# Fetching expert tokens by indirect DMA and adding results by accumulating DMA, in place of one-hot products

## The chip, the cores and the metric

The kernel runs on one core of one Trainium2 chip. The metric is device time in microseconds, the median of several runs of the whole kernel. The core's engines work side by side and meet only at semaphores: TensorE (PE, matrix products; PEld is its weight load), VectorE (DVE), ScalarE (ACT), GpSimd (POOL) and SyncE (SP, which here only issues DMAs).

## The reference, cut to what matters

The input x has 16 batch rows of 256 tokens of 128 channels. Three steps are added to it: an expert layer at half weight, a linear recurrence with two projections, and the same expert layer again.

```
x = x + 0.5 * ffn(layernorm(x), gate_w, w1, w2)
x = x + attn(layernorm(x), W_in, b_in, log_A, B_vec, C, D)
x = x + 0.5 * ffn(layernorm(x), gate_w, w1, w2)

ffn:  probs = softmax(x @ gate_w)                       # 8 experts
      top_p, top_idx = top_k(probs over tokens, 64)     # each expert picks 64 of 256 tokens of a batch row
      xin = x[top_idx]                                  # gather
      y = gelu(xin @ w1[e]) @ w2[e] * top_p             # 128 -> 512 -> 128, gelu with erf
      out = zeros.at[top_idx].add(y)                    # scatter, a token can have several experts
attn: u = x @ W_in + b_in;  h_t = A * h_{t-1} + B * u_t, A = -exp(log_A)
      out = h @ C + x * D                               # D has one number a channel
```

## The kernel before

Four batch rows make a group; there are four groups, and two expert layers, so eight phases (0 to 3 the first layer, 4 to 7 the second). In a phase each of the 8 experts has 4 x 64 = 256 slots. A unit is one phase and one expert: 64 units in all, numbered n = 8 x phase + expert. Most products run in fp16 with every operand split into a high and a low part (three products instead of one).

For each group: `ffn_stats` and `ffn_norm` (VectorE), `ffn_rstd` and `xn_low` (GpSimd) make the normed rows `xn` as high and low parts in SBUF; `xn_turn` and `scores` (TensorE) give the gate. Phases are ranked two at a time: `a_round` (VectorE) finds the 8 largest eight times, `topk_double`, `turn_topk` and `topk_spread` put indices `idx_s` and weights `top_s` on 128 partitions.

Tokens reach their slots by products. `build` (VectorE) compares an iota row with the indices and makes four one-hot tiles a batch row; `turn_onehot` (TensorE) turns them, `turned_copy` (ScalarE) brings them to SBUF, `gather` multiplies them with the high and low parts of the rows into two PSUM banks, and `xin_copy` (ScalarE) with `low_copy` (VectorE, in phases 0, 3, 5 and 7) writes `xin`. A phase's first `up` waits for all its four batch rows.

A unit is `up` (24 instructions with `w1s`, of which 12 in each half), two `gelu` on 512 elements, `high` (ScalarE, or VectorE for 15 units) and `h_parts` (VectorE) for the two parts of the hidden values, and `down`. For a pair of units `y_copy`, `turn_y` and `y_weigh` give weighted rows `yf`, `y_high_copy` and `y_low` (GpSimd) split them into `ys`, and when a phase's four pairs are there `scatter_in_turn` multiplies them with the one-hot tiles of a batch row; `o_copy` and `x_update` (GpSimd) add the sums to `x`, which stays in SBUF throughout. In the last phase four banks are used and VectorE adds. SP stores each group of `x` when it is done.

The recurrence has eight steps a (two batch rows each): `att_stats`, `att_norm`, `att_turn`, `att_in_proj`, `bt_make`, `att_scan`, `att_out_proj`, `att_add`; x times D is done by `att_skip` on GpSimd.

The order on every engine is written out by hand as a list of calls. Each engine works its list in order, and a call begins with its semaphore waits, so that a late call holds all that is listed behind it. The weights are scaled to powers of two at the start (`squares`, `w_sum`, `weight_scale`, `w1_parts`, `w2_scale`, `w2_cast` and GpSimd's low parts).

Of the kernel before, what the change touches and what calls it, by code (L numbers as in the profile page):

```python
# [33 lines left out]
def macaron_kernel(nc, x_d, w_in_d, b_in_d, log_a_d, b_vec_d, c_d, d_d, gate_d, w1_d, w2_d, out_d):  # L34
# [4 lines left out]

    B, T, C = x_d.shape  # L40
    E, _, H = w1_d.shape
    P = 128
# [9 lines left out]
    SLOTS = GB * CAP  # L52
    UNITS = NPH * E
    ROUNDS = CAP // 8
    BUFS = 4
    assert C == P and SLOTS == 256 and 2 * CAP == P and HC == 4 and NG == 4 and TH == 2 and E == 8
# [5 lines left out]
    Y_SCALE = 2.0 ** -15  # L62
# [5 lines left out]
    DVE_HIGH = {0: (1, 4, 7), 2: (2, 6), 4: (2, 6), 6: (1, 3, 5, 7), 7: (1, 3, 5, 7)}  # L68
    DVE_LOW_COPY = (0, 3, 5, 7)

    def on_dve(n):
        return n % E in DVE_HIGH.get(n // E, ())

    def act_highs(n):

        return sum(not on_dve(m) for m in range(n + 1))

    def low_copies(p):

        return GB * sum(k < p for k in DVE_LOW_COPY)  # L80

    ctx = ExitStack()
    with ctx:
# [9 lines left out]
        hf = w1f[:, :, :].rearrange("p e h -> p (e h)").rearrange("p (u s) -> p u s", u=BUFS)  # L93
# [6 lines left out]
        d_row = sb("d_row", [P, C])  # L100
        b_in = sb("b_in", [P, 1])
# [8 lines left out]
        iota = sb("iota", [P, T], FP16)  # L110
        half_neg = sb("half_neg", [P, CT])
        amax = sb("amax", [P, 2 * PAIRS + 1])
# [18 lines left out]
        xn = sb("xn", [P, NG, 2, GT, C], FP16)  # L131
        xt = sb("xt", [P, 2, CT, 2, P], FP16)
        za = sb("za", [P, CT, C])
        zd = sb("zd", [P, CT, C])
        zt = sb("zt", [P, CT * P])
# [16 lines left out]
        idx_s = sb("idx_s", [P, NG, PAIRS, GB])  # L152
        top_s = sb("top_s", [P, NG, PAIRS, GB])

        xo = sb("xo", [P, GB, TH, C])
        onehot = sb("onehot", [P, 3, GB, PAIRS, T], FP16)
        onehot_t = sb("onehot_t", [P, 2, TH, PAIRS * P], FP16)
        xin = sb("xin", [P, 2, 2, E, GB, CAP], FP16)
        hs = sb("hs", [P, BUFS, 2, HC * SLOTS], FP16)
        yt = sb("yt", [P, GB, 2, CAP])  # L160
        yf = sb("yf", [P, 2, GB, C])
        ys = sb("ys", [P, 2, GB, PAIRS, C], FP16)

        ps = ctx.enter_context(nc.psum_tensor("ps", [P, 8, 512], FP32))
        ATT, Y, TURN, GA, GB_BANK = 3, 4, 5, 6, 7
        att_ps, turn_ps, y_ps = ps[:, ATT, :], ps[:, TURN, :], ps[:, Y, :]
        FINAL_BANKS = [GA, GB_BANK, ATT, 0]
        gate_sum, w_sums = ps[:, 0, 0:1], (ps[:, 1, 0:1], ps[:, 2, 0:1])
# [70 lines left out]
        def _(pool):  # L242
# [163 lines left out]
        def _(act):  # L406
# [1884 lines left out]
```

## Time and profile before

| What | us |
|---|---|
| median of 3 runs (lowest, highest) | 406.81 (406.51, 408.02) |
| profiled execution, whole | 409.87 |
| its span, first to last instruction | 408.1 |
| TensorE / weight load busy | 320.6 / 259.3 |
| VectorE, ScalarE, GpSimd busy | 319.4, 296.2, 163.2 |
| mean granted TensorE clock | 0.961 |
| DMAs issued on GpSimd's queue | none |

Busy time is a share of the span; an engine with 80% can still be what everything waits for in one stretch and idle in another. In a group's row the number behind the bar is its busy time, then the mean of one instruction, then the idle time of the engine just before these instructions and who ended it. A time "to landing" is counted from the issue of a DMA to the arrival of its last byte.

### The profile page before, as it was taken

To read this page: it belongs to the slowest core of one execution; us is meant where nothing else is said; L and a number is where in the kernel's file an instruction comes from. 1 tells how busy PE (TensorE), PEld (TensorE's weight loads), DVE (VectorE), ACT (ScalarE), POOL (GpSimd) and SP (SyncE) were. 2 spreads that over 40 slices of the span, in tenths; PEclk is the share of its full clock that TensorE was granted. 3 is DMA by queue.
4 is the path that set the end of the run, shared out by engine and by line. 5 is a ranking of instruction groups with operands and counts; after the bars stand their busy time and mean duration, and the time that the engine had idled before them with its cause. 6 is when DMAs were issued, how large, how long until landed. Compare 5 with 4: busy or idle time off the path is not lost.

```text
span 408.1 us, 8032 instructions
## 1 busy us (share of the span) xinstructions
PE 320.6 (79%) x3022; PEld 259.3 (64%) x3022; DVE 319.4 (78%) x865; ACT 296.2 (73%) x412; POOL 163.2 (40%) x141
## 2 busy tenths in 40 slices
PE   0420685789599789999968698998987687999995
PEld 0420443568487567779857565787876474888974
DVE  5779459956989999998688899989978890688553
ACT  1559469499886779878975269896997339988741
POOL 4508007620628535874223575442533530013151
PEclk9999999699899999999989779999999969999999
DMA  7930000000000000000000000000000101000011
GB/s 237 312 88 0 0 2 3 0 2 2 0 2 0 2 2 2 0 2 2 2 2 2 0 2 1 2 2 2 0 2 2 51 2 51 2 2 2 2 51 53
DMA packets 11494, 9.10 MB, mean 22 GB/s; under 512 B 832, under 2 KB 9408, under 8 KB 11456
## 3 DMA queue, kind: packets, MB, share of 16 engines
q1 hardware_dynamic: 11456, 8.59, 7.2%
q8 instruction: 24, 0.39, 0.4%
q14 instruction: 14, 0.11, 0.1%
HBM read 6.49 MB, written 2.10 MB: 21 GB/s over the span
## 4 chain that ended last, share of the span: by engine, by line
PE 38%; DVE 35%; ACT 13%; issue 7%; POOL 4%; DMA 1%; DVEq 0%; SPq 0%; ACTq 0%
PE ps L1668 12%; PE ps L1652 8%; PE ps L1686 7%; DVE onehot L1129 5%; DVE hs L1151 4%; PE ps L1634 4%; DVE zf L993 4%; DVE hseq L1042 3%; ACT w1f L463 3%; ACT hs L471 3%; DVE stats L982 2%; PE ps L1677 2%; DVE idx L1092 2%; PE ps L1623 2%; DVE za L993 2%
## 5 line engine op out<-in xcount | busy, mean ns | idle before, releaser
L1652 PE MATMUL ps<-xin,w1s 128*128 128x256 f16 x768 | 104.0, 275 | 6.9 <-ACT w1f L463 4.6
L1668 PE MATMUL ps<-hs,w2s 128*128 128x256 f16 x768 | 103.5, 278 | 7.0 <-DVE hs L1151 4.0
L1151 DVE SCALAR_TENSOR_TENSOR hs<-w1f,h_scale,hs 128x1024 f16<-128x1024 f32 x64 | 86.3, 1349 | 27.8 <-ACT hs L471 23.9
L463 ACT ACTIVATE w1f<-ps,gelu_scale 128x512 f32<-128x512 f32 x128 | 86.5, 694 | 9.1 <-PE ps L1652 8.4
L280 POOL TENSOR_TENSOR ys<-yf,ys 128x512 f16<-128x512 f32 x31 | 45.4, 1464 | 109.1 <-ACT ys L483 109.1
L1652 PEld LDWEIGHTS ps<-xin,w1s 128*128 128x128 f16 x768 | 73.4, 98 | 22.3 <-ACT w1f L463 7.3
L1668 PEld LDWEIGHTS ps<-hs,w2s 128*128 128x128 f16 x768 | 75.2, 100 | 19.2 <-DVE hs L1151 4.9
L471 ACT ACTIVATE hs<-w1f,h_scale 128x1024 f16<-128x1024 f32 x49 | 56.7, 1157 | 2.1 <-PE ps L1668 1.5
L1686 PE MATMUL ps<-ys,onehot 128*128 128x128 f16 x512 | 39.4, 240 | 8.1 <-ACT xo L490 6.1
L1686 PEld LDWEIGHTS ps<-ys,onehot 128*128 128x128 f16 x512 | 34.8, 109 | 12.2 <-ACT xo L490 9.8
L1634 PE MATMUL ps<-onehot_t,xn 128*128 128x512 f16 x128 | 35.5, 402 | 6.4 <-DVE xin L1137 2.6
L1129 DVE TENSOR_SCALAR onehot<-iota,idx_s 128x256 f16<-128x256 f16 x128 | 40.4, 383 | 0.1
L286 POOL TENSOR_TENSOR x<-x,xo 128x256 f32<-128x256 f32 x28 | 25.7, 919 | 34.7 <-ACT xo L490 34.5
L445 ACT COPY onehot_t<-ps 128x1024 f16<-128x1024 f16 x32 | 32.7, 1021 | 8.5 <-PE ps L1623 8.2
L256 POOL TENSOR_TENSOR rstd<-var_eps,half_neg 128x4 f32<-128x4 f32 x16 | 19.6, 1225 | 45.9 <-DVE var_eps L989 45.9
L1159 DVE TENSOR_TENSOR yf<-ps,top_s 128x512 f32<-128x512 f32 x32 | 22.0, 687 | 13.8 <-PE ps L1677 8.5
L490 ACT ACTIVATE xo<-ps,out_scale 128x256 f32<-128x256 f32 x28 | 13.3, 473 | 24.6 <-PE ps L1686 24.4
L483 ACT CAST ys<-yf 128x512 f16<-128x512 f32 x32 | 19.9, 621 | 14.0 <-DVE yf L1159 12.6
L262 POOL TENSOR_TENSOR xn<-zf,xn 128x512 f16<-128x512 f32 x16 | 20.5, 1279 | 21.6 <-DVE xn L1016 21.6
L1623 PE MATMUL ps<-ident,onehot 128*128 128x128 f16 x256 | 22.1, 236 | 6.7 <-DVE onehot L1129 3.3
L1623 PEld LDWEIGHTS ps<-ident,onehot 128*128 128x128 f16 x256 | 18.1, 107 | 13.8 <-DVE onehot L1129 7.5
L477 ACT COPY yt<-ps 128x512 f32<-128x512 f32 x32 | 18.7, 585 | 10.6 <-PE ps L1668 8.1
(111 smaller groups left out, 466.7 us busy)
## 6 DMA issues: line engine op xcount, KB each, us to landing
w1f<-in_L_ffn_w_dram SPq DMA_DIRECT2D x2, 1024.0 KB, 9.7
x<-in_L_attn_x_dram SPq DMA_DIRECT2D x3, 512.0 KB, 7.2
out_dram<-x SPq DMA_DIRECT2D x3, 512.0 KB, 3.2
x<-in_L_attn_x_dram SPq DMA_DIRECT2D x2, 256.0 KB, 3.4
out_dram<-x SPq DMA_DIRECT2D x2, 256.0 KB, 2.4
w_in<-in_L_attn_W_in_dram SPq DMA_DIRECT2D x1, 64.0 KB, 4.1
c_mat<-in_L_attn_C_dram SPq DMA_DIRECT2D x1, 64.0 KB, 3.0
d_row<-in_L_attn_D_dram SPq DMA_DIRECT2D x1, 64.0 KB, 3.4
```

What stands on the lines that cost most here:

```text
L280: nc.gpsimd.tensor_tensor(lo, yf[:, yp % 2, :, :], hi, ALU.subtract).then_inc(y_split, 1)
L286: nc.gpsimd.tensor_tensor(x[:, lo:lo + TH, :], x[:, lo:lo + TH, :], xo[:, b, :, :], ALU.add).then_inc(x_updated, 1)
L445: nc.scalar.copy(onehot_t[:, sb_ % 2, :, :].rearrange("p h s -> p (h s)"), ps[:, bank, :].bitcast(FP16)).then_inc(turned_copied, 1)
L463: nc.scalar.activation(hf[:, n % BUFS, j * 512:(j + 1) * 512], ps[:, (2 * n + j) % 3, :], ACT.Gelu, scale=gelu_scale[:, :]).then_inc(gelu_ ...
L471: nc.scalar.activation(hs[:, n % BUFS, 0, :], hf[:, n % BUFS, :], ACT.Copy, scale=h_scale[:, :]).then_inc(h_high, 1)
L1129: last = nc.vector.tensor_scalar(onehot[:, p % 3, b, q, :], iota[:, :], idx_s[:, p % NG, q, b:b + 1], None, ALU.is_equal)
L1151: nc.vector.scalar_tensor_tensor(hs[:, u, 1, :], hf[:, u, :], h_scale[:, :], hs[:, u, 0, :], ALU.mult, ALU.subtract).then_inc(h_low, 1)
L1623: last = nc.tensor.transpose(dst[:, h, q, :], onehot[:, p % 3, b, q, h * P:(h + 1) * P], ident16[:, :])
L1634: last = nc.tensor.matmul(ps[:, bank + part, :], xn[:, p % NG, part, b * TH + h, :], onehot_t[:, sb_ % 2, h, :], start=(h == 0), stop=(h = ...
L1652: last = nc.tensor.matmul(ps[:, (2 * n + j) % 3, m * SLOTS:(m + 1) * SLOTS], w1s[:, a, e, k4 * P:(k4 + 1) * P], xin[:, p % 2, b, e, :, :]. ...
L1668: last = nc.tensor.matmul(dst, w2s[:, a, e, k4, :], hs[:, n % BUFS, b, k4 * SLOTS:(k4 + 1) * SLOTS], start=(k4 == 0 and k == 0), stop=(k4 ...
L1686: last = nc.tensor.matmul(ps[:, bank, h * C:(h + 1) * C], onehot[:, p % 3, b, q, h * P:(h + 1) * P], ys[:, part, b, q, :], start=(h == 0 a ...
```

## The change

The one-hot tiles, their turns, the gather products, the scatter products and the additions on GpSimd are gone. In their place:

- SP copies x once into a DRAM tensor `mid` (2 MB), and writes the normed rows of each phase (high and low part side by side, 512 bytes a token) into a DRAM tensor `rows`.
- For each unit `fetch` (GpSimd) issues two indirect DMAs of 128 rows each into a ring of eight units; `turn_in` (TensorE) turns the rows of two units into one bank, and `xin_copy` (ScalarE) copies it. A unit's `up` now waits only for its own tokens.
- The weighted rows `yf` (three buffers of a pair) are added in fp32 by `add_rows` (GpSimd): for each unit two accumulating indirect DMAs of 128 rows into `mid` (first layer) or the output (second layer). Rows of different units can be the same, so each waits for the one of the same half before it.
- `x_read` (SP) brings finished rows back for the recurrence, `x_write` stores them to the output, on which the second layer adds.

Besides, Gelu runs once on 1024 elements, `high` is always on ScalarE, the weights' low parts move from GpSimd to VectorE, x times D becomes a product with a diagonal matrix in `att_out_proj`, the final factor moves into `y_copy`, and all lists of calls are written anew.

```diff
-            def build(sb_):
-                    last = nc.vector.tensor_scalar(onehot[:, p % 3, b, q, :], iota[:, :],
-                                                   idx_s[:, p % NG, q, b:b + 1], None, ALU.is_equal)
...
-                        last = nc.tensor.matmul(ps[:, bank + part, :], xn[:, p % NG, part, b * TH + h, :], onehot_t[:, sb_ % 2, h, :],
...
+            def fetch(n):
+                p, e = divmod(n, E)
+                pool.wait_ge(placed, phases_placed(p))
+                pool.wait_ge(rows_out[p], 2 * 16)
+                if n >= RING:
+                    pool.wait_ge(in_turned, TURN_OF[n - RING] + 1)
+                for h in range(HALVES):
+                    nc.gpsimd.indirect_dma_start(out=fetched[:, n % RING, h, :], out_offset=None, in_=rows_d[p],
+                                                 in_offset=bass.IndirectOffsetOnAxis(ap=places[:, p % NG, h, e:e + 1], axis=0)
+                                                 ).then_inc(tokens_in[n % RING], 16)
+            def add_rows(n, h):
+                p, e = divmod(n, E)
+                pool.wait_ge(y_weighed, n // 2 + 1)
+                pool.wait_ge(homed, phases_placed(p))
+                if n > 0:
+                    pool.wait_ge(added[h], 16 * n)
+                else:
+                    pool.wait_ge(mid_in, 16)
+                if p >= NG and e == 0:
+                    pool.wait_ge(x_out[2 * (p % NG) + h], 16)
+                nc.gpsimd.indirect_dma_start(out=sums_d[p // NG],
+                                             out_offset=bass.IndirectOffsetOnAxis(ap=homes[:, p % NG, h, e:e + 1], axis=0),
+                                             in_=yf[:, n // 2 % 3, h, n % 2, :], in_offset=None, compute_op=ALU.add
+                                             ).then_inc(added[h], 16)
...
+            def turn_in(k):
+                for n in TURNS[k]:
+                    hold(tokens_in[n % RING], 2 * 16 * (n // RING + 1))
+                hold(in_copied, asked["in"])
+                for i, n in enumerate(TURNS[k]):
+                    for part in range(2):
+                        for h in range(HALVES):
+                            last = nc.tensor.transpose(dst[:, i, part, h * P:(h + 1) * P],
+                                                       fetched[:, n % RING, h, part * C:(part + 1) * C], ident16[:, :])
...
             def y_weigh(yp):
+                if yp >= 3:
+                    for h in range(HALVES):
+                        dve.wait_ge(added[h], 16 * (2 * (yp - 3) + 2))
...
+                    nc.tensor.matmul(dst, hseq[:, rows], c_mat[:, :], start=True, stop=False)
+                    last = nc.tensor.matmul(dst, zt[:, a % 2, rows], d_mat[:, :], start=False, stop=True)
...
+            sp.dma_start(mid_d, x_d.rearrange("b t c -> (b t) c")).then_inc(mid_in, 16)
```

How the lists move is seen best on GpSimd. Before, around the first units (`rstd` is the power of the norms, `xn`, `w1s` and `w2s` are low parts), its list reads:

```order
L262 TENSOR_TENSOR xn<-zf,xn 128x512 [waits xn_high] x2
L300 TENSOR_TENSOR w1s<-w1f,w1s 128x512 [waits w1_high] x8
L256 TENSOR_TENSOR rstd<-var_eps,half_neg 128x4 [waits ln_var]
L291 TENSOR_TENSOR w2s<-w2f,w2s 128x512 [waits w2_high]
L291 TENSOR_TENSOR w2s<-w2f,w2s 128x512
```

Now (`fetched<-rows` is a fetch, `mid<-yf` an addition into DRAM) the same place reads, from phase 0's last fetches to the first additions:

```order
L341 DMA fetched<-rows0,places 128x256 [waits rows_out0,placed]
L341 DMA fetched<-rows0,places 128x256
L327 TENSOR_TENSOR xn<-zf,xn 128x4x128 [waits xn_high]
L341 DMA fetched<-rows1,places 128x256 [waits in_turned,rows_out1,placed]
L341 DMA fetched<-rows1,places 128x256
L321 TENSOR_TENSOR rstd<-var_eps,half_neg 128x4 [waits ln_var]
L356 DMA mid<-yf,homes 4096x128 [waits mid_in,homed,y_weighed] x2
L341 DMA fetched<-rows1,places 128x256 [waits in_turned,rows_out1,placed]
...
L356 DMA mid<-yf,homes 4096x128 [waits added0,homed,y_weighed]
L356 DMA mid<-yf,homes 4096x128 [waits added1,homed,y_weighed]
```

The norms' work now stands in one queue with fetches and additions, and each addition waits for the one of its half before it.

At the end, GpSimd's list before held the last low parts of results (`ys`) and the last additions to x:

```order
L286 TENSOR_TENSOR x<-x,xo 128x256 [waits o_copied]
L280 TENSOR_TENSOR ys<-yf,ys 128x4x128 [waits y_high] x3
L286 TENSOR_TENSOR x<-x,xo 128x256 [waits o_copied] x4
L280 TENSOR_TENSOR ys<-yf,ys 128x4x128 [waits y_high] x4
L286 TENSOR_TENSOR x<-x,xo 128x256 [waits o_copied] x4
L280 TENSOR_TENSOR ys<-yf,ys 128x4x128 [waits y_high] x3
```

Now it ends with the last fetches and, behind them, the additions of units 56 to 63 in pairs (the last two rows below come seven times):

```order
L341 DMA fetched<-rows7,places 128x256 [waits in_turned,rows_out7,placed]
L341 DMA fetched<-rows7,places 128x256
L356 DMA out_dram<-yf,homes 4096x128 [waits added0,x_out6,homed,y_weighed]
L356 DMA out_dram<-yf,homes 4096x128 [waits added1,x_out7,homed,y_weighed]
L356 DMA out_dram<-yf,homes 4096x128 [waits added0,homed,y_weighed]
L356 DMA out_dram<-yf,homes 4096x128 [waits added1,homed,y_weighed]
```

Such stretches, in which an addition has only that of the other half between itself and the one it waits for, hold 16 of the 63 steps from one unit's additions to the next.

On TensorE the way from the ranking to the first unit before, with one-hot turns (`onehot`), gathers (`onehot_t,xn`) and the first `up` (`xin,w1s`):

```order
L1610 MATMUL ps<-ident,top 128x64
L1611 MATMUL ps<-ident,idx 128x64
L1623 MATMUL ps<-ident,onehot 128x128 x16
L1634 MATMUL ps<-onehot_t,xn 128x512 x4
L1741 MATMUL ps<-amax,ones 128x1 x4
L1623 MATMUL ps<-ident,onehot 128x128 x8
L1634 MATMUL ps<-onehot_t,xn 128x512 x4
...
L1634 MATMUL ps<-onehot_t,xn 128x512 x8
L1652 MATMUL ps<-xin,w1s 128x256 x12
```

Now four turns of fetched rows stand there:

```order
L1608 MATMUL ps<-ident,top 128x64
L1609 MATMUL ps<-ident,idx 128x64
L1623 MATMUL ps<-ident,fetched 128x128 x4
L1641 MATMUL ps<-xin,w1s 128x256 x12
L1623 MATMUL ps<-ident,fetched 128x128 x4
```

A unit's tokens are turned just ahead of it, and no product of another batch row stands between.

## Rows read from the trace of the kernel before

**Rows 1.** The page's first part: busy time of each engine.

```profile
PE 320.6 (79%) x3022; PEld 259.3 (64%) x3022; DVE 319.4 (78%) x865; ACT 296.2 (73%) x412; POOL 163.2 (40%) x141
```

**Rows 2.** Busy time by stretch: us, busy (instructions) by engine, clock, DMA, GB/s.

```profile
0.00:41.00 41.00, 8.50 (x93) 7.60 (x93) 30.02 (x130) 23.32 (x33) 19.14 (x26) 1.00 0.54 159
41.00:58.00 17.00, 11.99 (x59) 7.09 (x60) 7.26 (x30) 8.13 (x11) 0.00 (x0) 1.00 0.00 1
58.00:390.00 332.00, 287.54 (x2724) 233.69 (x2722) 275.13 (x699) 259.61 (x361) 138.28 (x110) 0.95 0.02 5
```

**Rows 3.** The start in order of time: start us, us, engine, line.

```profile
36.77 1.19 DVE L1101 COPY top<-top 64x128 f32<-64x128 f32 x1
40.53 0.17 DVE L1120 COPY idx_s<-ps 64x16 f32<-64x16 f32 x1
...
57.74 1.47 PE L1652 MATMUL ps<-xin,w1s 128*128 128x256 f16 x12 [0.99 <-DVE xin L1137]
73.80 1.28 DVE L1151 SCALAR_TENSOR_TENSOR hs<-w1f,h_scale,hs 128x1024 f16<-128x1024 f32 x1
```

**Rows 4.** Groups by line: out<-in xcount, then busy us, mean ns, idle before.

```profile
L471 ACT ACTIVATE hs<-w1f,h_scale 128x1024 f16<-128x1024 f32 x49 | 56.7, 1157 | 2.1 <-PE ps L1668 1.5
...
L280 POOL TENSOR_TENSOR ys<-yf,ys 128x512 f16<-128x512 f32 x31 | 45.4, 1464 | 109.1 <-ACT ys L483 109.1
...
L1129 DVE TENSOR_SCALAR onehot<-iota,idx_s 128x256 f16<-128x256 f16 x128 | 40.4, 383 | 0.1
...
L1686 PE MATMUL ps<-ys,onehot 128*128 128x128 f16 x512 | 39.4, 240 | 8.1 <-ACT xo L490 6.1 <-POOL ys L280 1.5
...
L1634 PE MATMUL ps<-onehot_t,xn 128*128 128x512 f16 x128 | 35.5, 402 | 6.4 <-DVE xin L1137 2.6 <-ACT onehot_t L445 1.8 <-ACT xin L456 1.7
...
L445 ACT COPY onehot_t<-ps 128x1024 f16<-128x1024 f16 x32 | 32.7, 1021 | 8.5 <-PE ps L1623 8.2
...
L993 DVE TENSOR_SCALAR zf<-x,mv,rstd 128x128 f32<-128x128 f32 x64 | 22.1, 407 | 1.9 <-POOL rstd L256 1.8
...
L483 ACT CAST ys<-yf 128x512 f16<-128x512 f32 x32 | 19.9, 621 | 14.0 <-DVE yf L1159 12.6 <-PE ps L1686 1.2
...
L256 POOL TENSOR_TENSOR rstd<-var_eps,half_neg 128x4 f32<-128x4 f32 x16 | 19.6, 1225 | 45.9 <-DVE var_eps L989 45.9
...
L490 ACT ACTIVATE xo<-ps,out_scale 128x256 f32<-128x256 f32 x28 | 13.3, 473 | 24.6 <-PE ps L1686 24.4
...
L993 DVE TENSOR_SCALAR za<-x,mv_a,rstd_a 128x128 f32<-128x128 f32 x32 | 9.3, 353 | 0.5 <-POOL rstd_a L266 0.3 <-DVE idx_s L1120 0.2
...
L1733 PE MATMUL ps<-c_mat,hseq 128*128 128x128 f32 x64 | 8.8, 281 | 2.0 <-DVE hseq L1042 1.1 <-ACT bt L430 0.8
```

**Rows 5.** Single lines of GpSimd: duration in ns, min/median/max.

```profile
L256 POOL TENSOR_TENSOR rstd<-var_eps,half_neg x16: 1006/1017/1992, 5.6 to 291.3; 128x4 f32<-128x4 f32 x16
L266 POOL TENSOR_TENSOR rstd_a<-var_eps_a,half_neg x8: 1012/1043/2004, 128.2 to 249.5; 128x4 f32<-128x4 f32 x8
L262 POOL TENSOR_TENSOR xn<-zf,xn x16: 1150/1156/2130, 9.6 to 296.1; 128x512 f16<-128x512 f32 x16
```

**Rows 6.** SP's last issue of the start, in order of time.

```profile
23.44 0.44 SPq L231 DMA_DIRECT2D log_a<-in_L_attn_log_A_dram  x1
```

**Rows 7.** The page's parts 2 and 6: GB/s by slice, and landing.

```profile
GB/s 237 312 88 0 0 2 3 0 2 2 0 2 0 2 2 2 0 2 2 2 2 2 0 2 1 2 2 2 0 2 2 51 2 51 2 2 2 2 51 53
...
out_dram<-x SPq DMA_DIRECT2D x2, 256.0 KB, 2.4
w_in<-in_L_attn_W_in_dram SPq DMA_DIRECT2D x1, 64.0 KB, 4.1
```

**Rows 8.** VectorE's builds and GpSimd beside them, in order of time.

```profile
58.31 0.87 DVE L1129 TENSOR_SCALAR onehot<-iota,idx_s 128x256 f16<-128x256 f16 x4
...
65.98 3.63 DVE L1129 TENSOR_SCALAR onehot<-iota,idx_s 128x256 f16<-128x256 f16 x4
66.14 1.16 POOL L262 TENSOR_TENSOR xn<-zf,xn 128x512 f16<-128x512 f32 x1 [1.27 <-DVE xn L1016]
```

More of the change, by code:

```diff
@@ L61, in macaron_kernel, with casts, wide, split_units @@
     H_SCALE = 2.0 ** -4
-    Y_SCALE = 2.0 ** -15
     EXP_BITS = 0x7F800000
     ROUTED = [(0, 1), (2, 3), (4, 5), (6, 7)]
[L68 to L80, printed above, removed]
+    SINGLES = 2
+    TURNS = [(n,) for n in range(SINGLES)] + [(n, n + 1) for n in range(SINGLES, UNITS, 2)]
+    TURN_OF = {n: k for k, units in enumerate(TURNS) for n in units}
+    WIDE = {}
+    ACT_HIGH = (0, 1, 2, 3)
+    def casts(c):
+        return sum((k in ACT_HIGH) == (c in ACT_HIGH) for k in range(c + 1))
+    def wide(n):
+        return n % E // 2 in WIDE.get(n // E, ())
+    def split_units(n):
+        return sum(not wide(m) for m in range(n + 1))
+    def routing_of(p):
+        return [k for k, phases in enumerate(ROUTED) if p in phases][0]
+    def phases_placed(p):
+        r = routing_of(p)
+        return sum(len(phases) for phases in ROUTED[:r]) + ROUTED[r].index(p) + 1
     ctx = ExitStack()
@@ new lines, in _ @@
+            high(3)
+            gelu(4)
+            high(4)
+            gelu(5)
+            xin_copy(4)
+            high(5)
+            y_copy(1)
+            xt_copy(4)
+            gelu(6)
+            gelu(7)
+            high(6)
+            xin_copy(5)
+            high(7)
+            xt_copy(5)
+            y_copy(2)
+            gelu(8)
+            xt_copy(6)
+            high(8)
+            gelu(9)
+            high(9)
+            y_copy(3)
+            xt_copy(7)
+            softmax_exp(1)
@@ new lines, in of_parity @@
+                def of_parity(k, par):
+                    lo = k * RW + g * GB * E
+                    return turn_ps[par * CAP:(par + 1) * CAP, lo:lo + GB * E].rearrange("p (h o e) -> p h o e", h=HALVES, o=2)[:, :, par, :]
+                for par in range(2):
+                    rows = slice(par * CAP, (par + 1) * CAP)
+                    nc.vector.tensor_copy(weights[rows, p % NG, :, :], of_parity(1, par))
+                    last = nc.vector.tensor_copy(places[rows, p % NG, :, :], of_parity(0, par))
@@ L1229, in _ @@
[L1229 to L1232 removed]
+            topk_spread(1)
+            w1_low(1)
+            w2_low(0)
+            w1_low(2)
+            w2_low(1)
+            w1_low(3)
+            w2_low(2)
             ffn_stats(4)
[L1234 removed]
+            w2_low(3)
+            h_parts(0)
             ffn_stats(5)
[L1236 removed]
+            h_parts(1)
             ffn_norm(4)
[L1238 removed]
+            xn_high_part(4)
@@ L1627, in gather @@
[L1627 to L1637 removed]
+                asked["topk"] += len(ROUTED[r])
```

2095 lines of the change are left out of this document (951 added, 1144 removed).

## The prediction

> **What bounds the kernel now.** I read the page's first part, then the busy times by stretch, then the start of the program in order of time, the groups by line, and last what concerns GpSimd and DMAs: its own lines, SP's issues, landing times. No engine is the bound over the whole span: TensorE, VectorE and ScalarE are busy 320.6, 319.4 and 296.2 of 408.1 us, GpSimd 163.2 [rows 1]. Two parts can be told apart [rows 2]: 58 us before the experts run at pace, in which TensorE is busy 20 us, and a body from 58 to 390 us in which it is busy 287.5 of 332 us, 87%. In the first part the reader is to see a chain: the ranking ends on VectorE, the indices are copied out by 40.7 us, the first product of an expert starts only at 57.7, and the first low part of a hidden value at 73.8, since VectorE has builds of one-hot rows and norms before it [rows 3].
>
> The profiled execution took 409.87 us beside a span of 408.1: 1.8 us lie around it. It is 0.7% above the median of 406.81. I sum against the span, add 1.8 and take 0.7% off.
>
> **What is taken away.** On TensorE the gather products (35.5 us) and the scatter products (39.4) go; 256 turns of one-hot rows become 256 turns of fetched rows of the same shape; D as a matrix doubles the 64 instructions of the last attention product, +8.8. TensorE falls to 320.6 - 35.5 - 39.4 + 8.8 = 254.5. VectorE loses the builds, 40.4, and gains the eight low parts of weights at 1.28 each, +10. ScalarE loses the one-hot copies (32.7), the high parts of results (19.9) and the copies of sums (13.3) and gains 33 copies of fetched tokens at the same 1.02 (+33.7) and 15 high parts at 1.157 (+17.4) [rows 3, 4]. So each of the three has about 255 to 290 us left. If they bounded it: first product at 46.5 (below), 254.5 - 8.5 = 246 us of TensorE at the same 87% = 284, and 8 us of tail (copy, turn and weighing at some 0.6 each, two additions in line at 3.0 each), together 339 us.
>
> **What is added.** GpSimd gets 256 DMAs that it issues itself: for each of 64 units (phase, expert) two fetches of 128 rows and two accumulating DMAs of 128 rows. No row of before shows an indirect DMA or any DMA on that queue, so its cost g on GpSimd is bounded. From below: SP issues a small DMA in 0.44 us [rows 6], 113 us for 256. From above: GpSimd's costliest kind of instruction, 512 elements a partition, means 1.46 us with its stretched cases [rows 4], 375 us. Nothing excludes either, and below nothing it can't be, as instructions are added. The nearest row is GpSimd's shortest work of its own programs, the power on 4 elements a partition: 1.017 us, median [rows 5], with cases of twice that where VectorE is in the way. I take 1.1, a little over that median: 256 x 1.1 = 282 us. The Trainium skill ("DMA: Bandwidth & Descriptors", the section "Latency and other measured facts") puts the first byte of a DMA of GpSimd at about 1 us, for its emission; taken as g that is 256 us, which no row here shows.
>
> GpSimd keeps 16 + 8 powers and 16 low parts of norms. Of these 12, 8 and 12 come after the first fetch: 12 x 1.017 + 8 x 1.043 + 12 x 1.156 = 34 us [rows 5]. So a unit takes 4 x 1.1 + 0.5 = 4.9 us of GpSimd and 246 / 64 = 3.8 us of TensorE: GpSimd, now idle 60%, becomes the engine that sets the pace.
>
> **When it can start.** The first fetch waits for the indices, today at 40.7 [rows 3]. Eight small instructions of the second weight scale and one 1.28 us low part come ahead of it on VectorE (+2.5), half of the index copies go (-0.5) and the doubling of the ranking, whose first copy took 1.19 us beside GpSimd's weight work, shrinks as that work leaves GpSimd (-1): about 42 us. It also waits for phase 0's rows in DRAM. SP writes them behind a new copy of x in DRAM, 2 MB read and 2 MB written. SP's queue is busy until 23.9 [rows 6]; at the 312 GB/s of the busiest slice 4.2 MB are 13.4 us, and two stores of 256 KB at 2.4 [rows 7] end near 42 too. At half that rate it would be 55; I keep 42. From there: two fetches 2.2, flight 1.9, turns 0.6, copy 1.0: first product near 47.7 instead of 57.7 (46.5 for a fast g). The first low part of a hidden value then follows about 54 instead of 73.8.
>
> **What GpSimd waits for.** (a) Each accumulating DMA waits until the one of the same half before it has landed. A 256 KB store lands 2.4 us after its issue, of which some 0.5 is the issue: flight 1.9 [rows 7]. Where two fetches stand between, they and the other half's DMA (3.3 us) cover it. In 16 of 63 steps nothing stands between but the other half: each costs 1.1 + 1.9 - 2.2 = 0.8, together 13 us. (Upper end, the slowest 64 KB load: 4.1 to landing, 2.6 a step, 41 us.) (b) At three later rankings the fetches of the next phases wait behind VectorE; from ranking to indices it was 3.9 us at the start [rows 3]: 3 x 4 = 12 us. (c) The last DMA's flight and the end: 3 us, in place of today's stores of the output.
>
> Sum: 42 + 282 + 34 + 13 + 12 + 3 = 386 us of span; with g open it is 121 + 240 g. Plus 1.8, minus 0.7%: **384 us**, 5.5% under the median. The gain is the earlier start (some 10 us) and a pace of 4.9 us a unit where today's body takes 332 / 64 = 5.2. Fetching rows is not itself quicker than the products: one-hot work of 75 us on TensorE is swapped for 282 on an engine that had room for 245.
>
> **The rivals.** (1) GpSimd's DMA is cheap and the three other engines bound it: g under 0.9, where 121 + 240 g meets 339. For it: SP's 0.44. Against: SP's issue has no program that reads 128 indices. Time 339 to 350 of span.
>
> (2) The slower one: GpSimd's DMA costs over 1.19 us, the point where 121 + 240 g passes 407. The place is its queue, in order, in which norms, fetches and additions stand behind each other; once it is late, y buffers fill (three pairs), VectorE holds at the weighing, and the other engines idle. At 1.46 the span is 472. For it: the power's mean is 1.225 against its median of 1.017 [rows 4, 5]. Against: that stretch needs VectorE in the way.
>
> (3) The two engines' shared access decides. One build of four one-hot rows takes 0.87 us alone and 3.63 beside GpSimd's tensor work, of which one started at 66.14 [rows 8]: one engine is held while the other works. The Trainium skill ("SBUF — State Buffer", "SBUF: two separate sides") says that GpSimd cannot write descriptors while VectorE runs an instruction of two ports, so that its DMAs seem blocked; by that rule the forecast would have each such instruction added, and the trace agrees that there is a lock, though not for descriptors. If GpSimd stands still during the norms' scaling, 48 of 64 instructions of one kind (16.6 us) and all of the other (9.3) [rows 4], it is 386 + 26 = 412: not faster.
>
> (4) The change doesn't do what it says: additions are a chain over landings, not a stream. If landing takes the 4.1 us of the slowest 64 KB load, counted from an issue of 0.44, and 0.7 more for GpSimd's longer issue, the chain of one half, 64 x 4.8 with no fetch hiding it, is 307 us; with the start, the 34 us and the 12 it is 395, and slower than before from 5.0 a step on.
>
> **Chances.** Forecast 0.42, with its own range of 361 to 409 (g 1.0 to 1.2); (1) 0.20; (2) 0.24; (3) 0.08; (4) 0.06. A measurement of this kernel tells 0.5% from no change, 404.8 to 408.8. Faster: four fifths of the forecast, (1), and a little of (4): 0.57. Same: 0.05. Slower: the rest, 0.38. The range for 8 in 10 reaches from the floor of the other engines to g = 1.33: 340 to 440 us.
>
> **What would show it.** In the profile after, GpSimd's DMAs one behind the other for most of the span from 42 us on, about 1.1 us apart in the runs of fetches; the chain of waits led by GpSimd and its DMAs; TensorE's turns waiting for fetched rows; first product near 48; about 3 us from an addition to the next of its half where nothing stands between; TensorE busy near 255. The forecast is wrong if fetches stand 0.9 us apart or closer (then TensorE leads again) or 1.2 and more (slower than before), or if the first fetch waits past 45 us for the rows in DRAM.

## The result, and the profile after

The changed kernel takes 523.62 us (median of 4 runs, 522.46 to 525.81) beside 407.34 for the kernel before on the same chip: 1.286 times as long, with an interval of 1.281 to 1.292. The prediction was 384, with a range to 440. It was wrong, and on the wrong side; the second rival came true, further out than its 472.

The page of the kernel after, first part and chain of waits, against [rows 1]:

```profile
PE 311.2 (60%) x2434; PEld 248.0 (47%) x2434; DVE 263.8 (51%) x718; ACT 247.8 (47%) x268; POOL 401.4 (77%) x306
...
POOL 51%; issue 29%; DMA 7%; SPq 4%; PE 3%; DVE 3%; ACT 1%; POOLq 1%; DVEq 0%; ACTq 0%
POOL fetched L341 18%; POOL mid L356 15%; POOL out_dram L356 13%; DMA out_dram<-yf,homes 3%; SPq L267 2%; DMA rows<-xn 2%; POOL xn L327 2%; POOL rstd L321 2%; DMA mid<-yf,homes 2%; POOL rstd_a L331 1%; PE ps L1663 1%; DMA fetched<-rows,places 1%; DVE hs L1181 1%; DVE yf L1191 1%; DVE zf L1024 1%
```

GpSimd is now the longest-busy engine, where it had been the shortest, and half of the chain is its own work. Another 29% is "issue": time in which the engine on the chain waits for nothing that the profile shows. GpSimd's groups by line, after (busy, mean ns, then the idle time ahead and who ended it), which answer to [rows 4, 5]:

```profile
L341 POOL DMA_INDIRECT fetched<-rows,places x128 | 136.4, 1066 | 59.3 <-issue 35.5
...
L356 POOL DMA_INDIRECT out_dram<-yf,homes x64 | 109.4, 1709 | 24.1 <-issue 19.6
...
L356 POOL DMA_INDIRECT mid<-yf,homes x64 | 106.5, 1665 | 20.1 <-issue 17.5
```

A fetch is busy for 1.07 us, an addition for 1.69 (216 us / 128), and each stands behind some 0.3 us of "issue", 72.6 us in all (35.5 + 19.6 + 17.5). The timeline of GpSimd in the middle of the program (start, duration, in brackets the idle time ahead) shows the repeating unit:

```profile
180.12 0.99 POOL L341 DMA_INDIRECT fetched<-rows,places  x1 [0.19 <-issue]
181.42 0.97 POOL L341 DMA_INDIRECT fetched<-rows,places  x1 [0.30 <-issue]
182.70 1.62 POOL L356 DMA_INDIRECT mid<-yf,homes  x1 [0.30 <-issue]
184.62 1.59 POOL L356 DMA_INDIRECT mid<-yf,homes  x1 [0.30 <-issue]
186.52 1.01 POOL L341 DMA_INDIRECT fetched<-rows,places  x1 [0.30 <-issue]
187.84 0.98 POOL L341 DMA_INDIRECT fetched<-rows,places  x1 [0.30 <-issue]
188.84 1.05 POOL L331 TENSOR_TENSOR rstd_a<-var_eps_a,half_neg 128x4 f32<-128x4 f32 x1
190.08 1.70 POOL L356 DMA_INDIRECT mid<-yf,homes  x1 [0.19 <-issue]
```

From 180.12 to 186.52 one unit's worth of DMAs passes, two fetches and two additions: 6.4 us, where the forecast had 4.4. Nothing there waits for data. The others wait for GpSimd; the longest sums of the waits after:

```profile
ACT xin L640 <- PE ps L1623: 100.6, 25, 15.3
...
PE ps L1623 <- DMA fetched<-rows,places: 93.5, 24, 13.5
DVE hs L1181 <- ACT hs L658: 68.4, 22, 20.0
ACT hf L651 <- PE ps L1641: 63.3, 33, 4.5
```

In the order of the work: TensorE's turns wait 93.5 us for fetched rows, ScalarE's copies (`xin`) wait for the turns, its Gelu (`hf`) for the products of `up`, and VectorE's low parts (`hs`) for ScalarE.

### The profile page after: what moved, and what is told of

Read it like the earlier page. It is cut to its first block, busy times and chain, and to the rows that moved or that the text cites. A ratio compares the mean times of both kernels' runs of the same rounds, so it can differ in the third digit from the quotient of the medians.

```text
span 522.3 us, 6956 instructions
## 1 busy us (share of the span) xinstructions
PE 311.2 (60%) x2434; PEld 248.0 (47%) x2434; DVE 263.8 (51%) x718; ACT 247.8 (47%) x268; POOL 401.4 (77%) x306
## 3 DMA queue, kind: packets, MB, share of 16 engines
q0 software_dynamic: 22528, 16.79, 23.7%
## 4 chain that ended last, share of the span: by engine, by line
POOL 51%; issue 29%; DMA 7%; SPq 4%; PE 3%; DVE 3%; ACT 1%; POOLq 1%; DVEq 0%; ACTq 0%
POOL fetched L341 18%; POOL mid L356 15%; POOL out_dram L356 13%; DMA out_dram<-yf,homes 3%; SPq L267 2%; DMA rows<-xn 2%; POOL xn L327 2%; POOL rstd L321 2%; DMA mid<-yf,homes 2%; POOL rstd_a L331 1%; PE ps L1663 1%; DMA fetched<-rows,places 1%; DVE hs L1181 1%; DVE yf L1191 1%; DVE zf L1024 1%
## 5 line engine op out<-in xcount | busy, mean ns | idle before, releaser
L341 POOL DMA_INDIRECT fetched<-rows,places x128 | 136.4, 1066 | 59.3 <-issue 35.5
L356 POOL DMA_INDIRECT out_dram<-yf,homes x64 | 109.4, 1709 | 24.1 <-issue 19.6
L1641 PE MATMUL ps<-xin,w1s 128*128 128x256 f16 x768 | 121.4, 313 | 9.5 <-ACT xin L640 9.5
L356 POOL DMA_INDIRECT mid<-yf,homes x64 | 106.5, 1665 | 20.1 <-issue 17.5
L1181 DVE SCALAR_TENSOR_TENSOR hs<-hf,h_scale,hs 128x1024 f16<-128x1024 f32 x64 | 85.3, 1336 | 69.1 <-ACT hs L658 68.4
L651 ACT ACTIVATE hf<-ps,gelu_scale 128x1024 f32<-128x1024 f32 x64 | 71.0, 1110 | 63.6 <-PE ps L1641 63.3
L1641 PEld LDWEIGHTS ps<-xin,w1s 128*128 128x128 f16 x768 | 84.6, 112 | 32.2 <-ACT xin L640 13.4
L1623 PE MATMUL ps<-ident,fetched 128*128 128x128 f16 x256 | 26.9, 267 | 93.5 <-DMA fetched<-rows,places 93.5
L640 ACT COPY xin<-ps 128x1024 f16<-128x1024 f16 (+1 forms) x33 | 32.5, 985 | 100.6 <-PE ps L1623 100.6
L658 ACT ACTIVATE hs<-hf,h_scale 128x1024 f16<-128x1024 f32 x64 | 73.4, 1148 | 1.1
L1024 DVE TENSOR_SCALAR zf<-x,mv,rstd 128x128 f32<-128x128 f32 x64 | 24.8, 459 | 18.4 <-POOL rstd L321 9.6
L1673 PE MATMUL ps<-ident,yt 128*128 128x128 f32 x128 | 22.4, 302 | 6.5 <-ACT yt L665 5.6
```

The source lines that it names most:

```text
L341: nc.gpsimd.indirect_dma_start(out=fetched[:, n % RING, h, :], out_offset=None, in_=rows_d[p], in_offset=bass.IndirectOffsetOnAxis(ap=plac ...
L356: nc.gpsimd.indirect_dma_start(out=sums_d[p // NG], out_offset=bass.IndirectOffsetOnAxis(ap=homes[:, p % NG, h, e:e + 1], axis=0), in_=yf[ ...
L640: nc.scalar.copy(xin[:, lo:lo + len(units), :, :].rearrange("p u a s -> p (u a s)"), in_ps.bitcast(FP16)[:, 0:len(units) * 2 * SLOTS]).the ...
L651: nc.scalar.activation(hf[:, n % BUFS, :], ps[:, lo:lo + 2, :].rearrange("p a s -> p (a s)"), ACT.Gelu, scale=gelu_scale[:, :]).then_inc(g ...
L658: nc.scalar.activation(hs[:, n % BUFS, 0, :], hf[:, n % BUFS, :], ACT.Copy, scale=h_scale[:, :]).then_inc(h_high, 1)
L1024: last = nc.vector.tensor_scalar(z[:, t, :], x[:, tiles.start + t, :], m[:, t, 0:1], r[:, t:t + 1], ALU.subtract, ALU.mult)
```

## The experiments

**An index write in place of the addition.** The results are written to the same rows, but not added to them.

```diff
-   in_=yf[:, n // 2 % 3, h, n % 2, :], in_offset=None, compute_op=ALU.add
+   in_=yf[:, n // 2 % 3, h, n % 2, :], in_offset=None
```

> Leaves out the adding: the same indirect DMAs write their rows plainly instead of adding them; waits and order stay. Queue theory with accumulation as the dear part: the DMA falls from 1.69 us to a fetch's 1.07, 128 x 0.62 = 79 us less, about 444. If it is the direction (to DRAM, fp32) that makes it dearer: no change, 523. Landing theory: a plain write lands sooner than a read, add and write; some 20 to 60 us less without the DMA's own time on GpSimd falling.

Measured: 451.99 us, ratio 1.109 (1.097 to 1.120). GpSimd's rows and the packets of its queue, first with plain writes:

```profile
L356 POOL DMA_INDIRECT mid<-yf,homes x64 | 71.6, 1119 | 22.6 <-issue 16.0 <-DMA mid<-yf,homes 4.6 <-DVE yf L1191 2.0
L356 POOL DMA_INDIRECT out_dram<-yf,homes x64 | 67.8, 1060 | 26.2 <-issue 15.9 <-DMA out_dram<-yf,homes 9.2 <-DVE yf L1191 1.1
...
q0 software_dynamic: 8192, 16.79, 12.7%
```

and the queue of the kernel after, with additions:

```profile
q0 software_dynamic: 22528, 16.79, 23.7%
```

Accumulating costs GpSimd 0.6 us a DMA: 216 us become 139, and the time falls by 72. It is 8 us over the 444 expected, since cheaper DMAs lay the landings bare: the writes wait 13.8 us for them (4.6 + 9.2), where the additions waited 4.1. The bytes are the same; the packets are not. 256 DMAs make 8192 packets, 32 each; with additions, less the 4096 of the fetches, 18,432 remain for 128 DMAs: 144 each. That the packets are why GpSimd is busier fits these numbers but is not shown apart.

**No addition waits for the one before it.** Four DRAM tensors take the additions in turn, so that each waits for one four units back (the sum over them and the reading back of the first layer's result are left out).

```diff
-                    pool.wait_ge(added[h], 16 * n)
+                    landed(pool, n - 4, h)
...
-                nc.gpsimd.indirect_dma_start(out=sums_d[p // NG],
+                nc.gpsimd.indirect_dma_start(out=sums[n % 4],
```

> Leaves out the sum: each unit's results are added into one of four separate DRAM tensors (unit modulo 4), so that an addition waits for the one four units back instead of the one before it; x of the recurrence is then the input. The DMAs, their number, size and form stay. Queue theory (GpSimd's own time for 256 DMAs sets the span, 1.35 us a fetch and 2.0 an addition with the gap ahead): 515 to 525 us. Landing theory (an addition waits for the landing of its predecessor): the 128 additions no longer wait, under 480 us.

Measured: 516.5 us, ratio 1.267 (1.255 to 1.278): 7 us less. The additions alone, without the chain:

```profile
L361 POOL DMA_INDIRECT sums<-yf,places x128 | 217.7, 1701 | 36.7 <-issue 35.2 <-DVE yf L1198 0.9 <-PE ps L1630 0.3
```

Nothing waits for a landing any more and an addition still takes 1.70 us. The fourth rival falls.

**Half of the rows a fetch.** Each fetch reads 64 rows instead of 128; the other 64 partitions hold zeros (half of the tokens are left out).

```diff
-   nc.gpsimd.indirect_dma_start(out=fetched[:, n % RING, h, :], out_offset=None, in_=rows_d[p],
-                                in_offset=bass.IndirectOffsetOnAxis(ap=places[:, p % NG, h, e:e + 1], axis=0)
+   nc.gpsimd.indirect_dma_start(out=fetched[0:CAP, n % RING, h, :], out_offset=None, in_=rows_d[p],
+                                in_offset=bass.IndirectOffsetOnAxis(ap=places[0:CAP, p % NG, h, e:e + 1], axis=0)
```

> Leaves out half of each fetch: each of the 128 fetches brings 64 rows instead of 128, the other 64 partitions hold zeros. Queue theory, cost by the DMA: fetches stay near 1.07 us and the span at 520 to 525. Cost by the row: a fetch takes some 0.55 us, 128 x 0.5 = 65 us less, about 460.

Measured: 512.76 us, ratio 1.258 (1.247 to 1.268):

```profile
L341 POOL DMA_INDIRECT fetched<-rows,places x128 | 130.5, 1019 | 56.4 <-issue 36.3 <-DVE places L1161 19.5 <-DMA out_dram<-yf,homes 0.6
```

1.02 us in place of 1.07 for half the rows: the price is one of the DMA, not of the row. Of the 11 us that the time lies under the kernel after, 6 are this row (136.4 - 130.5) and 3 the additions (216 to 213); the rest was not taken apart.

**Plain DMAs in place of the fetches.** The same queue and size, 128 neighbouring rows (experts work on wrong rows).

```diff
-   nc.gpsimd.indirect_dma_start(out=fetched[:, n % RING, h, :], out_offset=None, in_=rows_d[p],
-                                in_offset=bass.IndirectOffsetOnAxis(ap=places[:, p % NG, h, e:e + 1], axis=0)
+   nc.gpsimd.dma_start(out=fetched[:, n % RING, h, :], in_=rows_d[p][h * P:(h + 1) * P, :])
```

> The changed kernel with each of its 128 fetches by indices replaced by a plain DMA of the same size on the same queue of GpSimd, which reads 128 neighbouring rows of the same tensor (leaves out the picking of tokens: experts work on the wrong rows). The 128 accumulating DMAs stay by indices. It measures the disputed cost by itself. Theory A (GpSimd pays for the indices, that it reads 128 of them and makes a descriptor for each): a plain DMA takes some 0.44 us on GpSimd, as SP's does before, 0.6 less than the 1.07 us of a fetch: 523 - 128 x 0.6 = 446 us, 435 to 460. Theory B (GpSimd pays for any DMA that it issues, indices or none): 515 to 525, with about 1.0 us of GpSimd to each plain DMA.

Measured: 444.92 us, ratio 1.089 (1.081 to 1.097). The group, and two places of the timeline:

```profile
L341 POOL DMA_DIRECT2D fetched<-rows x128 | 100.9, 1039 | 22.2 <-DVE places L1157 22.2
...
42.79 5.63 POOL L341 DMA_DIRECT2D fetched<-rows  x10 [22.16 <-DVE places L1157]
...
208.65 1.58 POOL L355 DMA_INDIRECT mid<-yf,homes  x1 [0.30 <-issue]
209.69 1.75 POOL L341 DMA_DIRECT2D fetched<-rows  x2
211.75 1.66 POOL L355 DMA_INDIRECT mid<-yf,homes  x1 [0.30 <-issue]
```

The mean of one, 1.04 us, reads as if nothing had changed, but plain DMAs overlap. The first ten take 5.63 us, 0.56 each from start to start, where the first ten by indices in the kernel after take 1.31 each (42.77 to 55.83). Later ones also start before the addition ahead of them ends (209.69 against 210.23), and no "issue" stands ahead of them. So the indices cost some 0.75 us a DMA, 96 us for 128 (an estimate from these two stretches), of which 79 reach the time: GpSimd's busy time falls by 57 us (401.4 to 344.6) and its "issue" gaps by 35 (72.6 to 37.2), while its waits for other engines and for landings grow by 13. A plain DMA is not far from the 0.44 of SP's issue. Theory A was right on the time with a wrong split of it. The queue has 22,528 packets in both kernels, so the price of the indices is not one of packets.

**The norms' work off the queue.** Powers and later low parts on VectorE (a reciprocal in place of the power: the square root is left out).

```diff
-   nc.gpsimd.tensor_tensor(rstd[:, c % 2, :], var_eps[:, c % 2, :], half_neg[:, :], ALU.pow)
+   nc.vector.reciprocal(r, ve)
...
-   nc.gpsimd.tensor_tensor(lo, zf[:, c % 2, :, :], hi, ALU.subtract)
+   nc.vector.tensor_tensor(lo, zf[:, c % 2, :, :], hi, ALU.subtract)
```

> The changed kernel, with GpSimd's work on the norms taken off its queue: its 24 powers and, from the fifth step of the second norm on, its 12 low parts stand on VectorE instead, behind the instruction that makes their input; the power is replaced by a reciprocal of VectorE (leaves out the square root, so the numbers are others, the amount of work is not). GpSimd keeps the first four low parts, which come before its first fetch, and all 256 DMAs. Theory A (GpSimd's queue sets the time and its parts add up): the 12 later low parts (12 x 1.51 us), 12 later powers of the second norm (12 x 1.30), 8 powers of the first (8 x 1.53) and some 0.3 us of gap ahead of each go, 18.1 + 15.6 + 12.3 + 9.6 = 56 us, and DMAs that stand less often beside VectorE's work stay as they are: 523 - 56 = 467 us, 460 to 475. Theory B (the chain of landings, or the memory that the DMAs share, sets the pace): the DMAs fill the freed time by waiting, 510 to 523. Theory C (the two engines get in each other's way): VectorE's added work stretches the DMAs further, 480 to 500.

Measured: 492.17 us, ratio 1.205 (1.196 to 1.214):

```profile
PE 297.8 (61%) x2434; PEld 238.9 (49%) x2434; DVE 262.5 (54%) x754; ACT 247.1 (50%) x268; POOL 358.5 (73%) x270
...
L341 POOL DMA_INDIRECT fetched<-rows,places x128 | 136.3, 1065 | 60.8 <-issue 36.0
L356 POOL DMA_INDIRECT mid<-yf,homes x64 | 109.2, 1706 | 23.5 <-issue 19.8
```

It gained 31 us, not 56. GpSimd's busy time fell by 43, of which 4 lie ahead of its first fetch and gain nothing. No gap went with it: a tensor instruction takes the place of part of the gap behind a DMA (at 188.84 above it starts right behind the fetch, and the next gap is 0.19 instead of 0.30), so the gaps grew by 3 us in all, and waits after the first fetch by some 4: 43 - 4 - 3 - 4 = 32. The DMAs' means hardly moved: theory C falls, and of A the queue is right but not the sum.

**Half of the additions.** Only the first half of each unit (the other half's results are left out).

```diff
             add_rows(0, 0)
-            add_rows(0, 1)
```

> The changed kernel with the accumulating DMAs of the first half of each unit alone, 64 instead of 128 (leaves out the adding of the other half's results; all products are made). A third point beside 128 and none. Theory A (time is GpSimd's queue, at 2.0 us for each addition, until the other engines bind at about 365 us, which the kernel without additions showed): 524 - 64 x 2.0 = 396 us, 388 to 405. Theory B (additions cost by a chain of landings in each half, and two chains run side by side): one chain gone leaves the other as long as it was, 500 us and more. Theory C (GpSimd's time for an addition is stretched by what the memory has to do): fewer additions become cheaper each, under 1.6 us in the mean, and the time falls under 385.

Measured: 439.93 us, ratio 1.076 (1.063 to 1.089); all three theories missed. Two groups, and the last additions in the timeline:

```profile
L356 POOL DMA_INDIRECT out_dram<-yf,homes x32 | 58.5, 1828 | 37.2 <-DMA out_dram<-yf,homes 26.7 <-issue 5.1 <-DVE yf L1127 2.7
L356 POOL DMA_INDIRECT mid<-yf,homes x32 | 54.7, 1708 | 23.8 <-DMA mid<-yf,homes 13.6 <-issue 10.2
...
405.16 1.58 POOL L356 DMA_INDIRECT out_dram<-yf,homes  x1 [2.62 <-DMA out_dram<-yf,homes]
409.27 1.56 POOL L356 DMA_INDIRECT out_dram<-yf,homes  x1 [2.53 <-DMA out_dram<-yf,homes]
413.28 1.56 POOL L356 DMA_INDIRECT out_dram<-yf,homes  x1 [2.44 <-DMA out_dram<-yf,homes]
```

GpSimd now waits 26.7 + 13.6 = 40 us for landings, and 396 + 40 makes 436 of the 440. With the other half's addition gone nothing stands between two of one half, and the step is 4.0 us, 1.57 of GpSimd's own and some 2.5 until the next can start. In the kernel after two additions of 2.0 fill just these 4.0 us. The chain was there; it was hidden behind the other half's additions.

**No additions.** The whole adding is left out; the recurrence and the second layer read x as it came in.

```diff
-            add_rows(0, 0)
-            add_rows(0, 1)
...
-                sp.wait_ge(added[a % 2], 16 * E * (a // 2 + 1))
+                sp.wait_ge(y_weighed, PAIRS * (a // 2 + 1))
```

> Leaves out all 128 additions; weighed rows stay in their buffers, and what waited for additions waits for the weighing. Queue theory: GpSimd keeps 128 x 1.35 + 57 = 230 us from 43 on, so it no longer bounds the span; what is left is the other engines' floor, which I put at 339 before, and 350 to 380 with the lower TensorE clock that idle stretches bring. Shared-access theory (GpSimd is slow because VectorE is in its way): fetches get no quicker and the span stays over 400.

Measured: 365.56 us, ratio 0.897 (0.890 to 0.904):

```profile
PE 267.9 (74%) x2434; PEld 220.2 (61%) x2434; DVE 258.4 (71%) x718; ACT 244.9 (67%) x268; POOL 191.4 (53%) x178
...
issue 33%; POOL 25%; PE 19%; ACT 8%; SPq 6%; DMA 5%; DVE 2%; POOLq 0%; ACTq 0%; DVEq 0%
...
L343 POOL DMA_INDIRECT fetched<-rows,places x128 | 140.5, 1098 | 91.8 <-DVE places L1029 56.5 <-issue 34.2 <-PE ps L1491 0.9
```

The span is 363 us, not the 339 put down for the other engines. That they alone bind here is not shown: a quarter of the chain is still GpSimd's own work. Fetches now wait 56.5 - 22.1 (the first) = 34 us for rankings. A fetch is no cheaper (1.10 us), as the shared-access theory had it, but the time lies far under its 400.

**Fetches beside the kernel before.** The kernel before, whole, with 128 fetches into a spare tile that nobody reads, two behind each of 64 instructions of GpSimd.

```diff
             x_update(0)
+            fetch()
+            fetch()
             x_update(1)
+            fetch()
+            fetch()
```

> The kernel before, whole, and beside it 128 DMAs by indices on GpSimd's queue, two behind each of 64 of its instructions (the low parts of results, the updates of x, five of the products with D), which read 128 rows of x of 512 bytes into a spare tile that nobody uses. It asks whether the queue of before has room for the fetches alone, when nobody waits for what they bring. Theory A (an engine idle 60% hides them): 163 us of its own work and 128 x 1.35 = 173 make 336 us of some 407, and the time is 405 to 415. Theory B (in-order queue: each pair holds the next low part or update up by 2.7 us, and TensorE's scatter products and the norms wait for these): 420 to 440. Theory C (GpSimd's DMAs hold VectorE up by their descriptors): over 440.

Measured: 478.07 us, ratio 1.169 (1.155 to 1.183). Theories A and B miss; C has the size, so its reason was put to the test: the same fetches, 103 of them, only where the trace of before shows GpSimd idle for 2 us or more:

```diff
+            fetch(12)
             y_low(0)
...
+            fetch(16)
             y_low(24)
```

> The kernel before, whole, with 103 of the same DMAs by indices into a spare tile, put only ahead of those of GpSimd's instructions before which the trace of before shows it idle for 2 us or more, one for each 1.35 us of that time (15 ahead of the fifth power of the second norm, 12 ahead of the first low part of results, 16 ahead of that of the 25th pair, the rest one to six). It asks why 128 of them spread evenly made 478 us of 408. Theory A (place in the queue: they were put between instructions that stand in a chain, and idle time lies in a few stretches): 405 to 415 us. Theory B (each such DMA costs the kernel some 0.55 us wherever it stands, 70 us / 128, by what it takes from VectorE, the memory or GpSimd's neighbours): 408 + 103 x 0.55 = 464, 450 to 470.

Measured: 413.61 us, ratio 1.009 (0.998 to 1.021). The DMAs themselves, first evenly spread, then in the gaps:

```profile
L265 POOL DMA_INDIRECT spare<-in_L_attn_x_dram,spare_row x128 | 141.9, 1109 | 29.7 <-issue 28.5
```

```profile
L269 POOL DMA_INDIRECT spare<-in_L_attn_x_dram,spare_row x103 | 115.7, 1123 | 27.1 <-issue 25.1
```

Each costs GpSimd the same, yet 128 cost the kernel 70 us, and 103 some 3, within the interval of none. So C falls as a price of each DMA wherever it stands; a part of the 70 us can be its own, as VectorE's busy time is 335.5 us with the fetches spread and 323.1 with them in the gaps, against 319.4. GpSimd's timeline between two phases, in the kernel before and with the fetches spread, shows why:

```profile
121.10 1.54 POOL L286 TENSOR_TENSOR x<-x,xo 128x256 f32<-128x256 f32 x1 [2.77 <-ACT xo L490]
122.99 2.46 POOL L286 TENSOR_TENSOR x<-x,xo 128x256 f32<-128x256 f32 x2 [0.35 <-ACT xo L490]
126.35 0.72 POOL L286 TENSOR_TENSOR x<-x,xo 128x256 f32<-128x256 f32 x1 [0.91 <-ACT xo L490]
...
128.16 2.00 POOL L266 TENSOR_TENSOR rstd_a<-var_eps_a,half_neg 128x4 f32<-128x4 f32 x2
```

```profile
121.78 1.53 POOL L301 TENSOR_TENSOR x<-x,xo 128x256 f32<-128x256 f32 x1 [0.40 <-ACT xo L635]
...
126.83 0.74 POOL L301 TENSOR_TENSOR x<-x,xo 128x256 f32<-128x256 f32 x1
...
129.97 0.73 POOL L301 TENSOR_TENSOR x<-x,xo 128x256 f32<-128x256 f32 x1
...
133.09 0.73 POOL L301 TENSOR_TENSOR x<-x,xo 128x256 f32<-128x256 f32 x1
...
139.76 2.04 POOL L281 TENSOR_TENSOR rstd_a<-var_eps_a,half_neg 128x4 f32<-128x4 f32 x2
```

The four additions to x and the powers of the recurrence are a chain that the next phase waits for: from the first addition to the powers it was 7.1 us and is 18.0. It is so over the whole span: VectorE's waits for GpSimd's work sum to 2 us in the kernel before, 55 with the fetches spread and 2 with them in the gaps, TensorE's to 18, 39 and 21. An engine idle 60% of the span had no room there, and plenty elsewhere.

**D by a product, alone.** The kernel before with this one part of the change.

```diff
-            att_skip(0)
...
+   nc.tensor.matmul(dst, hseq[:, rows], c_mat[:, :], start=True, stop=False)
+   last = nc.tensor.matmul(dst, zt[:, a % 3, rows], d_mat[:, :], start=False, stop=True)
```

> The kernel before with one part of the change alone: D by a second product into the same bank in place of the two GpSimd instructions a step (8 steps); fetching and adding stay one-hot products. It takes 16 instructions of 512 elements a partition (some 23 us) off GpSimd, which is idle 60%, and puts 32 products (about 8.8 us by the doubled group) on TensorE, 2.1% of the span. Theory A (the part does not matter, the loss is all in GpSimd's queue of DMAs): 407 us, between 401 and 413, ratio 0.985 to 1.015. Theory B (TensorE sets the pace of before, so added products show): up to 416 us, ratio 1.02. A gain beyond 1.5% would mean that GpSimd's tensor work beside VectorE's builds cost the kernel before more than the prediction thought.

Measured: 405.58 us beside 407.68, ratio 0.995 (0.992 to 0.998). So this part of the change is not the loss. It is the one version that computes the whole reference and is a little faster than both kernels:

```profile
PE 323.5 (80%) x3086; PEld 265.0 (65%) x3086; DVE 308.5 (76%) x866; ACT 295.9 (73%) x412; POOL 132.8 (33%) x125
```

The 64 added products take 12.4 us of TensorE, 275 ns each, where the prediction added 8.8.

## Why the prediction was wrong

**The step that failed** is the term 256 x g, "I take 1.1, a little over that median: 256 x 1.1 = 282 us". The mechanism was the forecast's own: GpSimd's queue sets the pace. Its size was not. Measured, a fetch takes 1.07 + 0.28 = 1.35 us and an addition 1.69 + 0.29 = 1.98, 1.66 in the mean, above the upper bound of 1.46 that was taken from a tensor instruction [rows 4]. Its own sign of being wrong, fetches 1.2 us apart or more, is in the timeline above: 1.30 (180.12 to 181.42). One price was put on two kinds of DMA; the index write without addition shows the accumulation to be 0.6 us of an addition, the plain DMAs show the indices to be some 0.75 of a fetch, and neither had a row before. And g was compared with the busy time of an instruction, where a queue needs the time from one start to the next.

With the measured g the forecast's own sum gives 121 + 240 x 1.66 = 519 against a span of 522.3. That it comes so near is in part luck: the 12 us for rankings did not come, while the norms' work took 39 us beside the DMAs instead of 34, and the end 6 instead of 3.

**GpSimd sets the pace:** right. The span adds up from its own rows: 42.8 to the first fetch, 391 busy from there (352 of DMAs), 73 of "issue" gaps, 9 of other waits and 6 behind its last addition, 522. Taking accumulation off (-72), the indices off (-79) or the norms off (-31) each moved the time; the landings (-7) and the rows of a fetch (-11) hardly did.

**The start:** right. GpSimd, TensorE and VectorE after, against [rows 3]:

```profile
42.77 1.21 POOL L341 DMA_INDIRECT fetched<-rows,places  x1 [22.13 <-DVE places L1158]
...
48.28 2.74 PE L1641 MATMUL ps<-xin,w1s 128*128 128x256 f16 x12 [0.68 <-ACT xin L640]
...
53.73 1.28 DVE L1181 SCALAR_TENSOR_TENSOR hs<-hf,h_scale,hs 128x1024 f16<-128x1024 f32 x1 [0.31 <-ACT hs L658]
```

Forecast were 42, 47.7 and about 54. The lead did not last: of the 768 `up` instructions of the group at L1641 (L1652 before) 96 had begun by 80 us, where before 46 had, but 144 by 120 us, where before 174 had.

**Landing waits,** 13 us: 5.3 by GpSimd's waits, 7 by the run without the chain, and the reason is the failed step again, since dearer additions cover the flight. That the flight is real the half of the additions showed: 2.5 us from the end of an addition to the next of its half, where the forecast had 1.9. In the run without the chain an addition lands 3.3 us after its issue, 1.7 behind GpSimd's part, so the flight itself was not put too low; 0.8 us more pass until the next starts.

**Later rankings,** 12 us: nothing in the kernel after, as GpSimd is late anyway; 34 us once it is not (no additions). The "339 together" for the other engines was not reached even there: 363, with TensorE at 267.9, not 254.5. What the three need by themselves no run shows.

**TensorE at 254.5:** measured 311.2. It stands idle in between, and its granted clock is 0.82 in the mean (0.96 before), between its two levels of 1.2 GHz (0.5) and 2.4 GHz (1.0); one `up` instruction takes 313 ns (275 before). It makes 3% of the chain, so little of that reaches the time.

**Rival 3, shared access:** there, and small. Over its medians (0.99 a fetch, 1.58 and 1.60 an addition) GpSimd's 256 DMAs spent 22 us. Two of the last additions beside VectorE:

```profile
492.68 1.28 DVE L1181 SCALAR_TENSOR_TENSOR hs<-hf,h_scale,hs 128x1024 f16<-128x1024 f32 x1 [3.94 <-ACT hs L658]
495.30 1.28 DVE L1181 SCALAR_TENSOR_TENSOR hs<-hf,h_scale,hs 128x1024 f16<-128x1024 f32 x1 [1.33 <-ACT hs L658]
```

```profile
493.10 2.29 POOL L356 DMA_INDIRECT out_dram<-yf,homes  x1 [0.30 <-issue]
495.69 2.31 POOL L356 DMA_INDIRECT out_dram<-yf,homes  x1 [0.30 <-issue]
498.31 1.54 POOL L356 DMA_INDIRECT out_dram<-yf,homes  x1 [0.30 <-issue]
```

The two that begin under a low part of VectorE take 0.76 longer than the one that does not; 0.86 and 0.89 us of the low part were left. Over the whole trace 20 of the 22 us lie in the 46 DMAs that start while such a low part runs (0.44 each); the 43 in which one only begins are 0.03 longer. It goes with the indices: in the run with plain fetches 21 of these start under a low part and are no longer than the others (1.03 against 1.04), while 28 additions that do take 2.13 against 1.63. The Trainium skill ("SBUF — State Buffer", "SBUF: two separate sides") says that an instruction of VectorE with two inputs in SBUF and one of GpSimd that reads SBUF shut each other out, and that whichever starts first keeps the ports until it ends. The trace agrees: a low part reads `hf` and `hs` from SBUF, and the DMA that starts second is the longer one. That what waits is the reading of the indices is a reading of these rows. It was the hidden values' low parts and not only the norms, as the rival had it. No run took the low parts away, so this is read from the traces, not shown by an experiment of its own.

**What stays open:** what the 0.3 us of "issue" ahead of an index DMA is made of, and what in an accumulation takes GpSimd's 0.6 us. A kernel that fetches by index and still scatters by products, as the 365 us without additions and the fetches in the gaps suggest, was not tried.

## What to carry to other kernels

Work handed to an idle engine is priced by the time from one start to the next of the very form that it will issue (indices, accumulation), and where no row shows that form, the range must reach beyond the dearest row of another kind. Idle time is read by stretch: the same DMA cost 0.55 us of the kernel where it was spread over GpSimd's list (70 us / 128) and next to nothing in a gap. And when one cost is taken away, look for the wait that it covered: half of the additions brought back 40 us of landings.

## What the runs showed of the hardware

On GpSimd a DMA by indices of 128 rows took 0.99 us in the median and 0.3 of gap, one of 64 rows 0.95 and 0.3; an index write without accumulation about the same; an accumulating one 1.58 to 1.60 and 0.3, with 144 packets in place of 32 for the same 64 KB. Plain DMAs of that size on that queue followed each other at 0.56 us, beside the 0.44 of an issue of SP [rows 6]. An addition of the same half could start 2.5 us after the one before it ended. A DMA by indices that started while VectorE ran a low part of the hidden values took 0.44 us longer in the mean; a plain one did not.
